# A fused attention and mixture-of-experts layer: side pieces kept off the ends of attention steps, routing steps two to a half period, gate products in column tiles

**Trace summary.** How to read it: one execution, slowest core, us unless ns; L and a number is a source line. 1 busy time by engine, 2 the same in 40 slices (tenths; PEclk the granted TensorE clock), 3 DMA queues, 4 the chain that set the end, 5 groups by cost and what they waited for, 6 DMA issues and landing times. The chain is left out here.

```text
span 571.0 us, 14568 instructions
## 1 busy us (share of the span) xinstructions
PE 519.8 (91%) x5900; PEld 188.4 (33%) x5900; DVE 263.1 (46%) x688; ACT 506.4 (89%) x592; POOL 155.3 (27%) x174
## 2 busy tenths in 40 slices
PE   3599788989999999999999999998999999999993
PEld 1234222323333333323333333322333333333331
DVE  4973766353233333445344443445444345454342
ACT  2587776988999999998999999997999999999992
POOL 2200134777775000003000000003000067777050
PEclk9799988999999999999999999998999999999997
DMA  5289223517323422221461414131320022233020
GB/s 153 66 234 298 66 67 24 68 48 183 74 55 70 59 54 55 47 54 30 110 118 29 79 30 80 29 56 46 96 66 21 22 60 80 76 80 80 11 60 18
DMA packets 97958, 42.10 MB, mean 74 GB/s; under 512 B 57056, under 2 KB 93664, under 8 KB 97888
## 3 DMA queue, kind: packets, MB, share of 16 engines
q1 hardware_dynamic: 92976, 32.53, 25.9%
q0 software_dynamic: 4096, 8.40, 5.9%
q10 hardware_dynamic: 816, 0.21, 0.2%
HBM read 15.88 MB, written 16.84 MB: 57 GB/s over the span
## 5 line engine op out<-in xcount | busy, mean ns | idle before, releaser
L519 ACT ACTIVATE probs<-ps 128x1024 f32<-128x1024 f32 x512 | 485.0, 1038 | 27.3 <-PE ps L971 25.4
L986 PE MATMUL ps<-probs,v_sb 128*32 128x512 f32 x2048 | 275.1, 610 | 7.6 <-DVE o_turned L693 6.5
L971 PE MATMUL ps<-queries,keys 32*128 32x512 f32 x1024 | 131.4, 502 | 15.9 <-ACT probs L519 4.2
L971 PEld LDWEIGHTS ps<-queries,keys 32*128 32x128 f32 x1024 | 49.6, 184 | 200.9 <-ACT probs L519 170.3
L487 POOL DMA_INDIRECT xs<-results_dram,info x64 | 61.3, 958 | 96.6 <-DMA results_dram<-results 61.6
L705 DVE SCALAR_TENSOR_TENSOR gated<-tanh_sb,ps 128x256 f32<-128x256 f32 x72 | 30.3, 421 | 121.2 <-ACT tanh_sb L528 120.6
L986 PEld LDWEIGHTS ps<-probs,v_sb 128*32 128x32 f32 x2048 | 49.4, 110 | 61.7 <-issue 34.0
L474 POOL DMA_INDIRECT slots_dram<-xs,slot_idx x64 | 63.3, 989 | 21.1 <-issue 19.2
L460 POOL TENSOR_TENSOR q_sq<-q_rows 128x1024 bf16<-128x1024 f32 x4 | 8.1, 2026 | 221.2 <-DVE q_rows L761 207.4
L993 PE MATMUL ps<-turned,routed_w 128*32 128x256 f32 x640 | 42.4, 382 | 0.7 <-DVE turned L733 0.7
L787 DVE COPY results<-ps 128x256 f32<-128x256 f32 x40 | 17.0, 424 | 47.0 <-PE ps L993 47.0
(11 more groups left out here) (135 smaller groups left out, 302.7 us busy)
## 6 DMA issues: line engine op xcount, KB each, us to landing
slots_dram<-zeros SPq DMA_DIRECT2D x1, 5120.0 KB, 19.0
results_dram<-results SPq DMA_DIRECT2D x40, 128.0 KB, 1.8
xs<-slots_dram SPq DMA_DIRECT2D x28, 160.0 KB, 4.3
queries<-q_high SPq DMA_DIRECT2D x30, 128.0 KB, 2.6
queries<-q_low SPq DMA_DIRECT2D x30, 128.0 KB, 2.6
base<-x SPq DMA_DIRECT2D x64, 32.0 KB, 1.9
out<-out_sb SPq DMA_DIRECT2D x32, 64.0 KB
xs<-x SPq DMA_DIRECT2D x3, 512.0 KB, 5.4
```

What stands on the lines that cost most here:

```text
L519: nc.scalar.activation(probs[:, to:to + 2, :], ps[:, s:s + 2, :], ACT.Exp, bias=-SHIFT).then_inc(exp_done, 1)
L971: last = nc.tensor.matmul(ps[:, (4 * u + g) % SCORE_BANKS, :], keys[rows, b % 2, c * P:(c + 1) * P], queries[rows, pair % 8, half * BANK:( ...
L986: last = nc.tensor.matmul(ps[32 * g:32 * g + 32, O_BANK, :], v_sb[:, b * TILES + c, :], probs[:, (4 * q + g) % RING, :], start=c == 0, sto ...
```

**Timings so far.**

| | before |
|---|---|
| time, median of 3 (lowest to highest) | 573.49 us (572.68 to 574.08) |
| profiled execution: own time, span | 572.72 us, 571.0 us |
| TensorE matmul busy | 519.8 us (91%) |
| ScalarE busy | 506.4 us (89%) |
| of it exponentials, x512 | 485.0 us |
| VectorE busy | 263.1 us (46%) |
| ScalarE idle ahead of exponentials, until scores were there | 25.4 us |
| TensorE idle until the output's transpose | 6.5 us |
| TensorE's mean granted clock, share of full | 0.972 |

**Reference program.**

```python
# x: [4, 1024, 128] f32; 16 heads of 8, one shared key/value head of 8
xn = layernorm(x)
q  = (xn @ Wq.T + bq) * 8**-0.5            # 128 columns
k, v = split(xn @ Wkv.T + bkv)             # 8 + 8 columns
attn = softmax(q.reshape(4, 16*1024, 8) @ k.T) @ v
attn = rearranged_to([4, 1024, 128]) @ Wo.T + bo
# experts: 8 routed (top 2, capacity 1280), 2 shared, all 128 wide
scores = softmax(xn @ gate_w.T)            # 4096 x 8
top_w, top_i = top_k(scores, 2); top_w /= sum(top_w)
# a token's place in an expert's list is a running count; places >= 1280 are dropped
y  = sum over the two experts e of w_e * (silu(xn @ Wg_e.T) * (xn @ Wu_e.T)) @ Wd_e.T
sh = silu(xn @ ws_gate.T) * (xn @ ws_up.T) @ ws_down.T
out = x + attn + y + sh
```

**Patch.**

- `place_side_work` skips each half period in which a step ends (t a multiple of 16), for every piece; before, only `up` and `shared` pieces were kept off it. Keys and queries of the next batch get earlier places. The table of weights has 0.6 in place of 1.6 for a gate piece, ranks are wanted from t = 41 in place of 43, and up to t = 49 the rate of pieces is 0.2 in place of 0.27 for a half period.
- In VectorE's loop, routing takes two steps in every half period, none where a step ends; before, it was one beside a side piece and two elsewhere.
- A gate piece (values and gate logits of a batch) was 8 matmuls with 128 tokens each as weights and 16 columns moving, its output with tokens on the partitions. Now it is 4 column tiles, with the 32 columns `wvg` (8 values, 8 gates, 16 zeros) as weights and 256 tokens moving in each. VectorE transposes the 128x256 result in blocks of 32x32 into an SBUF buffer and takes values and logits from there.
- The additions of the last pair's routed results stand ahead of the last `take_output`.
- The exponential of the gate logits stands one period later relative to the last gate piece.

The places that follow from it (t, piece):

| | before | after |
|---|---|---|
| gate 1, 2, 3 | 16, 22, 28 | 17, 23, 29 |
| shared and y pieces around the ranks | 34, 38, 41, 46, 49, 53, 56, 59, 63, 66, 69 | 33, 37, 43, 49, 52, 54, 56, 59, 62, 65 |
| rank | 44 | 41 |
| keys 1 (two halves), query 1 (two halves) | 73, 76, 80, 84 | 68, 71, 76, 79 |
| keys 2, query 2 | 200, 206, 209, 212 | 194, 197, 201, 206 |
| keys 3, query 3 | 330, 333, 336, 340 | 324, 327, 330, 333 |
| other pieces at a step's end | 16, 176, 272, 352, 464, 496 | none |
| last piece | 518 | 518 |

```diff
@@ -55,10 +55,10 @@
 HOLDS = {"turn": 2, "gate": 2, "shared": 3, "y": 2, "rank": 2, "keys": 3, "query": 3, "norm": 2, "range": 2,
          "up": 3, "down": 2, "mix": 2, "out": 2}
 
-WORK = {"turn": 0.65, "gate": 1.6, "shared": 0.9, "y": 0.9, "rank": 0.4, "keys": 0.9, "query": 0.9, "norm": 0.3, "range": 0.2,
+WORK = {"turn": 0.65, "gate": 0.6, "shared": 0.9, "y": 0.9, "rank": 0.4, "keys": 0.9, "query": 0.9, "norm": 0.3, "range": 0.2,
         "up": 0.9, "down": 0.5, "mix": 0.25, "out": 0.55}
 RATES = (0.27, 0.27, 0.31)
-RANKED_FROM = 43
+RANKED_FROM = 41
 ROUTED_FROM = 139
 KEPT = 13
 
@@ -72,8 +72,8 @@
     fixed = []
     for b in range(1, BATCHES):
         begin = CHUNKS_A_BATCH // 2 * b
-        fixed += [(begin - 56, ("keys", b, 0)), (begin - 52, ("keys", b, 1)),
-                  (begin - 48, ("query", b, 0)), (begin - 44, ("query", b, 1))]
+        fixed += [(begin - 62, ("keys", b, 0)), (begin - 59, ("keys", b, 1)),
+                  (begin - 55, ("query", b, 0)), (begin - 51, ("query", b, 1))]
     fixed += [(70, ("norm", 0)), (171, ("norm", 1)), (CHUNKS_A_BATCH - 20, ("norm", 2)),
               (CHUNKS_A_BATCH // 2 * 3 - 12, ("norm", 3)), (CHUNKS_A_BATCH // 2 * 3 - 4, ("range",))]
     fixed = sorted(fixed)
@@ -97,6 +97,9 @@
             ratio = (len(shared) - KEPT) / len(routed)
         elif phase == 1 and not routed:
             phase, done, from_t = 2, 0.0, t
+        if ends_step:
+            t += 1
+            continue
         task = None
         if first:
             task = first.pop(0)
@@ -105,14 +108,13 @@
             task, ranked = ("rank",), True
         elif fixed and t >= fixed[0][0]:
             task = fixed.pop(0)[1]
-        elif done <= RATES[phase] * (t - from_t):
+        elif done <= (RATES[phase] if t >= RANKED_FROM + 8 else 0.2) * (t - from_t):
             if phase == 1:
                 owed = len(shared) - KEPT > ratio * len(routed)
                 of = shared if owed and len(shared) > KEPT else routed
-                if not (ends_step and of[0][0] in ("up", "shared")):
-                    task = of.pop(0)
-                    if of is routed:
-                        routed_end = t
+                task = of.pop(0)
+                if of is routed:
+                    routed_end = t
             else:
                 if phase == 2 and last:
                     pair = last[0][1] * 4 + last[0][2]
@@ -121,7 +123,7 @@
                     if last[0][0] == "out" or t >= ready and (t >= gathered or pair >= 14):
                         if pair < 12 or not shared:
                             task = last.pop(0)
-                if not task and shared and not (ends_step and shared[0][0] == "shared"):
+                if not task and shared:
                     task = shared.pop(0)
         if task:
             at[t] = task
@@ -179,7 +181,7 @@
         wq = sb("wq", [P, EMBED])
         wkv = sb("wkv", [P, 2 * HEAD_DIM])
         wk = sb("wk", [P, P])
-        wvg = sb("wvg", [P, HEAD_DIM + ROUTED])
+        wvg = sb("wvg", [P, V_COLS])
         wo = sb("wo", [P, EMBED])
         wg = sb("wg", [P, SHARED, INNER])
         wu = sb("wu", [P, SHARED, INNER])
@@ -231,6 +233,7 @@
         out_sb = sb("out_sb", [P, 2, 2, EMBED])
 
         key_high = q_high
+        vl_turned = routed_hid[:, 0, :].rearrange("p (j c) -> p j c", c=V_COLS)
         tokens = xs[:, 0:2 * SLOT_TILES, :].rearrange("p (k j) e -> p k (j e)", k=2)
         gathered = xs[:, 2 * SLOT_TILES:2 * SLOT_TILES + 8, :]
         ao_t = xs[:, 2 * SLOT_TILES + 8:2 * SLOT_TILES + 12, :].rearrange("p (k c) e -> p k (c e)", k=2)
@@ -261,7 +264,7 @@
         scores_done, exp_done, pv_done = sem("scores_done"), sem("exp_done"), sem("pv_done")
         v_ready, o_taken, x_made = sem("v_ready"), sem("o_taken"), sem("x_made")
         side_written, side_read, tanh_done = sem("side_written"), sem("side_read"), sem("tanh_done")
-        logits_centred, logits_exp = sem("logits_centred"), sem("logits_exp")
+        logits_in, logits_centred, logits_exp = sem("logits_in"), sem("logits_centred"), sem("logits_exp")
         chosen, slots_ready, packed, info_out, info_in = (sem(n) for n in (
             "chosen", "slots_ready", "packed", "info_out", "info_in"))
         zero_filled, scattered = sem("zero_filled"), sem("scattered")
@@ -433,6 +436,7 @@
             nc.gpsimd.affine_select(out=ident[:, :], in_=ident[:, :], compare_op=ALU.not_equal, fill=1.0,
                                     base=0, pattern=[[-1, P]], channel_multiplier=1).then_inc(ident_ready, 1)
             nc.gpsimd.iota(row_no[:, 0:1], pattern=[[0, 1]], base=0, channel_multiplier=1).then_inc(ident_ready, 1)
+            nc.gpsimd.memset(wvg[:, HEAD_DIM + ROUTED:], 0.0).then_inc(ident_ready, 1)
             nc.gpsimd.memset(v_sb[:, :, HEAD_DIM:], 1.0)
             nc.gpsimd.memset(ones_bf[:, :], 1.0)
             nc.gpsimd.memset(before_bf[:, :], 1.0)
@@ -492,7 +496,7 @@
             act.dma_start(wq[:, :], wq_t).then_inc(weights_in, 16)
             act.dma_start(bq_col[:, :], bq.rearrange("(p a) -> p a", a=1)).then_inc(weights_in, 16)
             act.dma_start(wkv[:, :], wkv_t).then_inc(weights_in, 16)
-            act.dma_start(wvg[:, HEAD_DIM:], gate_t).then_inc(weights_in, 16)
+            act.dma_start(wvg[:, HEAD_DIM:HEAD_DIM + ROUTED], gate_t).then_inc(weights_in, 16)
             act.dma_start(bv_row[:, :], bkv[HEAD_DIM:].partition_broadcast(P)).then_inc(weights_in, 16)
 
             for h in range(HALVES):
@@ -532,7 +536,7 @@
                     if u < MAIN:
                         exponentials(2 * u + h)
                     gate(SIDE_AT.get(2 * (u - 1) + h))
-                if u == GATED_AT // 2 + 1:
+                if u == GATED_AT // 2 + 2:
                     act.wait_ge(logits_centred, 1)
                     nc.scalar.activation(route[:, 1, :], route[:, 1, :], ACT.Exp).then_inc(logits_exp, 1)
 
@@ -596,11 +600,13 @@
             logits = route[:, 0, :].rearrange("p (j e) -> p j e", e=ROUTED)
 
             def take_values(b):
-                vl = side[:, 0:TILES * (HEAD_DIM + ROUTED)].rearrange("p (j c) -> p j c", j=TILES)
+                vl = vl_turned[:, :, :]
                 dve.wait_ge(side_written, USE["gate", b] + 1)
+                nc.vector.transpose(vl.rearrange("p j c -> p (j c)"), side[:, 0:UNIT]).then_inc(side_read, 1)
+                dve.wait_ge(side_read, USE["gate", b] + 1)
                 nc.vector.tensor_tensor(v_sb[:, b * TILES:(b + 1) * TILES, 0:HEAD_DIM], vl[:, :, 0:HEAD_DIM],
                                         bv_row[:, :].unsqueeze(1).to_broadcast([P, TILES, HEAD_DIM]), ALU.add).then_inc(v_ready, 1)
-                nc.vector.tensor_copy(logits[:, b * TILES:(b + 1) * TILES, :], vl[:, :, HEAD_DIM:]).then_inc(side_read, 1)
+                nc.vector.tensor_copy(logits[:, b * TILES:(b + 1) * TILES, :], vl[:, :, HEAD_DIM:HEAD_DIM + ROUTED]).then_inc(logits_in, 1)
 
             def per_e(col):
                 return col.unsqueeze(2).to_broadcast([P, ALL_TILES, ROUTED])
@@ -620,7 +626,7 @@
             def routing():
 
                 dve.wait_ge(consts, 1)
-                dve.wait_ge(side_read, USE["gate", BATCHES - 1] + 1)
+                dve.wait_ge(logits_in, BATCHES)
                 step(nc.vector.tensor_reduce(out=route_col[:, 0, :], in_=logits, axis=AX.X, op=ALU.max))
                 yield
                 nc.vector.tensor_tensor(sc, logits, per_e(route_col[:, 0, :]), ALU.subtract).then_inc(logits_centred, 1)
@@ -806,7 +812,8 @@
                     if pair == 0:
                         dve.wait_ge(scattered, 16 * 2 * ALL_TILES)
                     nc.vector.tensor_copy(ao_t[:, pair % 2, :], side[:, 0:2 * P]).then_inc(side_read, 1)
-                    add_results(pair)
+                    if pair < PAIRS - 1:
+                        add_results(pair)
                 elif kind == "out":
                     _, b, a = task
                     pair = b * 4 + a
@@ -861,12 +868,14 @@
                     t = 2 * u + h
                     if t in SIDE_AT:
                         side_work(SIDE_AT[t])
+                    if u == MAIN - 1 and h == 1:
+                        add_results(PAIRS - 1)
                     if h == 0 and u and u % GROUPS_A_STEP == 0:
                         take_output(u // GROUPS_A_STEP - 1)
                     if t == TURNED_AT:
                         turn_tokens(0)
                     next(before, None)
-                    for _ in range(1 if t in SIDE_AT else 2):
+                    for _ in range(0 if t % (2 * GROUPS_A_STEP) == 0 else 2):
                         if t > GATED_AT:
                             next(routes, None)
                         if t > RANKED_AT:
@@ -925,17 +934,17 @@
 
         @block.tensor
         def _(pe):
-            pe.wait_ge(ident_ready, 1)
+            pe.wait_ge(ident_ready, 3)
 
             def turn_tile(b, j, bank, col):
                 pe.wait_ge(normed, b * TILES + j + 1)
```

(8 more changed lines are left out.)

**Effect.** Run time went down by 0.57%.

The changed kernel takes 569.91 us (median of 20, 565.87 to 571.56), beside 573.0 us for the kernel before in as many executions: ratio 0.9943, 95% interval 0.9927 to 0.996. It is faster, by 3 us and not by the 11 us forecast; 569.91 lies above the range. Ratios and intervals here leave out executions more than 1.5% above the fastest of their kernel; medians are of all.

What follows compares the result with a forecast made beforehand. ScalarE's exponentials (512 of about 1 us) were taken to bound the kernel, TensorE close behind. Gates 4.0, routing 3 and keys and queries 7 sum to 14 us, less 2.5 for collisions: 562.0 us predicted, range 556.0 to 568.5.

Steps and rivals of the forecast that it cites:

- Routing: From 60 to 100 us, hidden layers queue on VectorE behind routing steps; reordering VectorE's unchanged work was given 3 us.
- The way to the other side: Two routing steps a half period delay VectorE, TensorE half-clocked: routing loses 5 us, key stages gain nothing, 575 us; slower: 0.04.
- The 2.5 us taken off for collisions: Deduction for batch 1's second query piece one half period ahead of a step end, and hidden layers squeezed in routing.
- Keys and q: Around key and query pieces ScalarE idles 10.0 us; moving them between step ends should bring back 7.
- The collision that the prediction feared: First batch's second query piece still one half period ahead of a step end; part of the 2.5 us deduction.
- The gates: Gate pieces in column tiles cost TensorE 0.64 us, not 1.96; three on the path, so 4.0 us off.
- mostly idle: VectorE's state where it gets the gates' 128x256 transpose, some 0.4 us.
- The tail: Last pair's additions already run beside TensorE's product, so moving them gives nothing.

**Why the prediction missed.**

**The main cause of the measured outcome.** The changed kernel gains 3 us where 11 were forecast, because its change to the routing stage costs it 6 us: the ranks (the matmuls that start the running count of tokens per expert) moved from half period 44 to 41. With the ranks moved back to 44, which shifts one other piece by two half periods, the kernel took 563.76 us, ratio 0.9851, inside the forecast's range. The early ranks do two things. All 12 of VectorE's steps that give out slots now stand ahead of the transpose of the output that ends the third attention step, where 5 stood before; they are done in that order, so TensorE waited 5.3 us for the transpose and ScalarE 6.0 us for scores. And TensorE reaches the ranks before the experts are chosen and stands still for 4.3 us. The granted clock from 60 to 100 us fell from 0.91 to 0.79. The first of the two is enough by itself: with the ranks at 44 but the 12 slot steps again ahead of the transpose, the kernel took 569.52 us. With the ranks left at 41 and 6 slot steps ahead, four of ten executions took 563.2 to 568.0 us, and six took 571.3 to 572.9, so the second may cost as much at times; that isn't shown by a trace. The new places of keys and q gained 5.7 us when made alone.

**Routing: forecast 3 us faster, measured about 6 us slower. This is the step that failed.** The prediction said that VectorE's work there stays the same and only changes order, with fewer pieces among it and none at step ends, so that hidden layers wait less. That part came: TensorE's waits for VectorE's part of hidden layers in the whole span fell from 5.1 us in three to 0.6 in one. But the same new order made the waits of 5.3 and 4.3 us, which the prediction put at nothing, and the third and fourth steps took 49.5 us, not 43.7. The rule keeps *side pieces* off a step's end and pauses routing in the half period where the step ends; it doesn't look at how much of a serial chain has been put into VectorE's queue just ahead of it. Counting the steps placed ahead of t = 48 in the two programs (5 and 12) needs no run. In the table of places the ranks move from 44 to 41, which looks like a detail; with two steps a half period it is six steps of the chain, and the faster pace adds a seventh: all that follows the five shifts of the running count, down to the packed table. These seven took 6.9 us of VectorE (84.98 to 91.83 us), 2.4 of them one instruction beside an addition of GpSimd. Whether the rest of the new routing gains the 3 us isn't shown: with the ranks at 44 the two steps took 41.6 us, but 41.0 in a kernel with the old routing and only keys and q moved.

**The way to the other side named the right mechanism and the wrong lever.** It said that two routing steps a half period would delay VectorE, TensorE would fall to half clock, and the stage would lose 5 us; it also let the key stages gain nothing, and so ended at 575 us. The stage did lose that much. But with the old pace and the ranks still at 41 the kernel took 572.08 us: the pace of two helps by about 2 us, and the early ranks do the harm. The 2.5 us taken off for collisions were meant for less room for hidden layers and a query piece near a step's end; neither cost that.

**The clock.** In the changed kernel a set of eight value matmul records takes 1.07 us at 68.79 us. Behind TensorE's idle stretch of 4.32 us it takes 1.93 us (at 75.41 us, granted clock 0.50, so 1.2 GHz), at 83.36 us 1.06 again (clock 1.00, 2.4 GHz), and behind the stretch of 5.32 us 1.94. The Trainium skill, page "TensorE: Matmul & The Clock Gate", section "What's actually happening", says that the throttled state is the default and activity releases it; by that rule each long wait is paid a second time behind it, and the trace agrees (1.94 us for what takes 1.07). The stage's two waits are 9.6 us and its third and fourth steps 5.9 us longer than before; the kernel before had waits of its own there (2.52 and 2.12 us for hidden layers).

**Keys and q: forecast 7 us, measured 5 to 5.7.** Made alone, the move gave ratio 0.9901, 5.7 us; 5.0 us of the profiled execution's gain lies in the steps behind the routing stage. In the changed kernel, where all other pieces are kept off steps' ends too, these 28 steps gained 6.9 us. The mechanism was as said: the wait for the output's transpose went (2.5 us in the last of these stages), and from 378 to 396 us ScalarE idled 0.5 us in the kernel with keys and q alone moved, not 4.7. Why the size was a little high isn't shown by a run; it fits that some of the idle time around these pieces only moved with them, as in the changed kernel two of the steps that hold keys still take 17.1 and 17.0 us, where one with routed pieces alone takes 15.7. The collision that the prediction feared, a query piece one half period ahead of a step's end in batch 1, cost no wait of TensorE; one in batch 2 cost 0.8 us.

**The gates: forecast 4.0 us, measured about nothing.** In column tiles the piece does take 0.61 us on TensorE, not 1.96, as forecast. Made alone on the kernel before, the change gave ratio 0.9994 (0.994 to 1.0048). Two terms were missing. First, once TensorE is relieved, ScalarE bounds that stage: the second step fell from 18.1 to 15.4 us, which is 2.6 us and not 4.0, and ScalarE is busy for 14.7 of these 15.4 us. Second, there are four gate pieces, not three. The first one's reading stands on VectorE ahead of the normalisation of all other batches, on which the first token transposes wait, and it grew. These are VectorE's and GpSimd's lines, of the kernel before and then of the changed one:

```profile
22.50 0.21 DVE L601 TENSOR_TENSOR v_sb<-ps,bv_row 128x64 f32<-128x64 f32 x1
...
22.05 2.27 POOL L462 TENSOR_TENSOR k_sq<-k_rows 128x1024 bf16<-128x1024 f32 x1 [1.16 <-DVE keys L591]
```

```profile
23.02 0.44 DVE L605 STREAM_TRANSPOSE routed_hid<-ps 128x256 f32<-128x256 f32 x1
23.49 1.44 DVE L607 TENSOR_TENSOR v_sb<-routed_hid,bv_row 128x64 f32<-128x64 f32 x1
...
22.58 2.27 POOL L466 TENSOR_TENSOR k_sq<-k_rows 128x1024 bf16<-128x1024 f32 x1 [1.16 <-DVE keys L595]
```

The same addition of 64 columns takes 0.21 us when its input comes from PSUM and 1.44 us when both inputs come from SBUF while GpSimd reads SBUF; it ends at 24.93 us, as GpSimd's instruction does (24.85). For the other three gate pieces, with both inputs from SBUF and GpSimd idle, it takes 0.23 us. With the transpose, that delays the chain by 1.7 us, and the first step ended 1.9 us later. The prediction called VectorE mostly idle, which holds for 36 to 60 us but not for 20 to 36, where it was busy for 15.4 of 16 us in the kernel before:

```profile
20.00:36.00 16.00, 11.12 (x68) 2.67 (x68) 15.38 (x79) 12.16 (x13) 3.17 (x2) 0.68 0.55 139
```

With the first gate piece in its old form and the other three in column tiles, the first step ended at 42.39 us instead of 46.30 and the kernel took 567.07 us, ratio 0.99. That is also 2.0 us ahead of the kernel before, where the second gate piece stands at the step's end.

**The tail: forecast nothing, measured nothing.** From the last output transpose to the end of the span it is 9.9 us before and 9.8 after.

**A bound that the prediction didn't have.** A routing stage that ends earlier gains only until the first routed tokens are loaded. With the ranks at 44 their transpose began at 182.71 us behind a wait of 1.06 us for the load, and the ninth step took 17.6 us; with the first gate piece in its old form the wait was 3.25 us, up to 183.02 us, and the step took 21.2. In the changed kernel there is no such wait and the step takes 16.4 us. What sets the time of the load isn't shown.

**What stays open.** With the ranks at 41 and the slot steps held back, executions fell into two groups 8 us apart, and the profile is of the lower one, where TensorE's 4.1 us stall at the ranks cost little. What the upper group loses, and so whether the stall at the ranks is a second cause beside VectorE's order, isn't shown. The mean granted clock was 0.975 to 0.977 in the lower group and 0.964 to 0.967 in the upper, so TensorE spent more time at half clock there. The size of the loss varies too: with the first gate piece in its old form and the same 12 steps ahead of the transpose, TensorE waited 3.7 us and the third and fourth steps took 44.0 us.

**What to carry to other kernels.**

Where one engine serves both a serial chain and the release of a buffer that others wait for, count the chain's steps that the program puts ahead of each release; a change of three half periods in one piece's place was 6 steps of the chain and 6 us. A saving on one engine is worth only what its neighbour's floor leaves (2.6 of 4.0 us here), and every instance of a changed piece has to be placed, also the one in the prologue. And an operand moved from PSUM to SBUF can put a short VectorE instruction behind a long one of GpSimd.

**What the runs showed of the hardware.**

In the changed kernel each of GpSimd's four additions over 128x1024 in the routing stage holds a VectorE instruction until it ends; in the kernel before three of four do (2.49, 2.24 and 2.13 us). Two of the changed kernel's:

```profile
74.09 2.35 POOL L472 TENSOR_TENSOR base<-base,bo_row 128x1024 f32<-128x1024 f32 x1 [6.67 <-DMA base<-x]
...
74.20 2.28 DVE L651 TENSOR_SCALAR route_col<-route_col 128x32 f32<-128x32 f32 x1
...
88.81 2.34 POOL L472 TENSOR_TENSOR base<-base,bo_row 128x1024 f32<-128x1024 f32 x1 [5.17 <-DMA base<-x]
...
88.84 2.48 DVE L688 TENSOR_TENSOR pack<-route_col,slot 128x32 f32<-128x32 f32 x2
```

The first is an addition of a constant to 32 columns, 0.18 us in the kernel before and 2.28 us here, and it ends at 76.48 us, with GpSimd's (76.44). The four holds (2.52, 2.28, 1.98 and 2.48 us, the last with a second instruction in it) are 9.3 us of VectorE's time in this stage; each addition starts when its input has landed. The page "SBUF — State Buffer" of the Trainium skill, section "Who interferes with whom", says that VectorE and GpSimd share a pair of ports as an exclusive lock, and that whoever issues first has it for the whole instruction while the other is blocked. The traces agree, the addition of values above (0.23 and 1.44 us from SBUF, without and with GpSimd beside it) included.
